# Cutting 125-row transfers into 120 rows and 5 rows in a graph-transformer layer

### Which function is being tuned?

```python
xn = layernorm(x)                                  # x: (1250, 1024)
# graph part
u = xn @ root + bias
for r in range(8):
    mask = (edge_type == r)
    sums = segment_sum(xn[src] * mask[:, None], dst, 1250)
    cnt = segment_sum(mask, dst, 1250)
    u = u + (sums / max(cnt, 1)[:, None]) @ weight[r]
z = concat([u, xn], 1) @ w_gate + b_gate
h = tanh(u) * z + xn * (1 - z)
# attention part: 16 heads, relu features of q and k, softmax over the heads of each row
a = attention(xn) @ Wo + bo
x2 = x + h + a
# one LSTM step from a zero state
i, g, o = sigmoid(l @ Wi.T + b_i), tanh(l @ Wc.T + b_c), sigmoid(l @ Wo_.T + b_o)   # l = layernorm(x2)
out = x2 + o * tanh(i * g)
```

### Which lines change?

Each transfer that SyncE issues for 125 rows becomes two, one of rows 0 to 119 and one of rows 120 to 124, both counted by the same semaphore, whose waits go from 16 to 32 for each transfer. The q and k products, 128 rows, share their semaphores with the others; they are issued as two times 64 rows. Transfers issued by GpSimd and ScalarE, weights and the attention's loads stay as they are.

```diff
+CUT = 120
+
+def copy_rows(eng, dst, src, done):
+    eng.dma_start(dst[0:CUT], src[0:CUT]).then_inc(done, 16)
+    eng.dma_start(dst[CUT:TT], src[CUT:TT]).then_inc(done, 16)
...
             def load_x(i):
                 tile, rows = group_rows(x_rows, i)
-                sp.dma_start(tile, rows).then_inc(x_landed[i], 16)
+                copy_rows(sp, tile, rows, x_landed[i])
 
             def store_xn(i):
...
-                sp.dma_start(rows, tile).then_inc(xn_stored, 16)
+                copy_rows(sp, rows, tile, xn_stored)
...
-                    dst, src = io["qkT"][f0:f0 + P, c0:c0 + cn], stage[g % 4][:, 0:cn]
-                sp.dma_start(dst, src).then_inc(stored[g % 4], 16)
+                    for r in range(2):
+                        rows = slice(r * HD, (r + 1) * HD)
+                        sp.dma_start(io["qkT"][f0 + r * HD:f0 + (r + 1) * HD, c0:c0 + cn], stage[g % 4][rows, 0:cn]
+                                     ).then_inc(stored[g % 4], 16)
+                    return
+                copy_rows(sp, dst, src, stored[g % 4])
 
             def load_root(w):
...
-                sp.dma_start(ust[w % 2][:, :], io["tm"][NPAD + w * TT:NPAD + (w + 1) * TT, :]
-                             ).then_inc(root_landed[w % 2], 16)
+                copy_rows(sp, ust[w % 2][:, :], io["tm"][NPAD + w * TT:NPAD + (w + 1) * TT, :], root_landed[w % 2])
 
             def store_u(w):
                 sp.wait_ge(u_evac, w + 1)
-                sp.dma_start(window_rows(w), ust[w % 2][:, :]).then_inc(u_stored[w % 2], 16)
+                copy_rows(sp, window_rows(w), ust[w % 2][:, :], u_stored[w % 2])
...
             for i, (a, b) in enumerate(U_PARTS):
-                sp.dma_start(u[:, a:b, :], u_rows[:, a:b, :]).then_inc(u_landed[i], 16)
+                copy_rows(sp, u[:, a:b, :], u_rows[:, a:b, :], u_landed[i])
...
-                    sp.dma_start(dst[t % 2][:, :], src).then_inc(t_landed[t % 2][j], 16)
+                    copy_rows(sp, dst[t % 2][:, :], src, t_landed[t % 2][j])
...
-                sp.dma_start(y[t % 2][:, :], io["x2"][t * TT:(t + 1) * TT, :]).then_inc(x2_landed[t % 2], 16)
+                copy_rows(sp, y[t % 2][:, :], io["x2"][t * TT:(t + 1) * TT, :], x2_landed[t % 2])
```

More of the change, by code:

```diff
@@ L264, in wait_stage_free @@
             if g >= 4:
-                eng.wait_ge(stored[g % 4], 16 * (g // 4))
+                eng.wait_ge(stored[g % 4], 32 * (g // 4))
         def rounds_of(eng):
@@ L307, in store @@
                     f0 = m * D + (4 * h + dd) * P
-                    dst, src = io["qkT"][f0:f0 + P, c0:c0 + cn], stage[g % 4][:, 0:cn]
-                sp.dma_start(dst, src).then_inc(stored[g % 4], 16)
+                    for r in range(2):
[4 more added lines that the diff above has]
+                copy_rows(sp, dst, src, stored[g % 4])
             def load_root(w):
                 if w >= 2:
-                    sp.wait_ge(u_stored[w % 2], 16 * (w // 2))
+                    sp.wait_ge(u_stored[w % 2], 32 * (w // 2))
                 else:
@@ L317, in load_root @@
                     g = plan.first[16 + h] + w
-                    sp.wait_ge(stored[g % 4], 16 * (g // 4 + 1))
-                sp.dma_start(ust[w % 2][:, :], io["tm"][NPAD + w * TT:NPAD + (w + 1) * TT, :]
-                             ).then_inc(root_landed[w % 2], 16)
+                    sp.wait_ge(stored[g % 4], 32 * (g // 4 + 1))
+                copy_rows(sp, ust[w % 2][:, :], io["tm"][NPAD + w * TT:NPAD + (w + 1) * TT, :], root_landed[w % 2])
             def store_u(w):
                 sp.wait_ge(u_evac, w + 1)
-                sp.dma_start(window_rows(w), ust[w % 2][:, :]).then_inc(u_stored[w % 2], 16)
+                copy_rows(sp, window_rows(w), ust[w % 2][:, :], u_stored[w % 2])
             load_x(0)
@@ L348, in _ @@
                 store_u(w)
-            sp.wait_ge(xn_stored, 16 * len(GROUPS))
+            sp.wait_ge(xn_stored, 32 * len(GROUPS))
             sp.wait_ge(pad_stored, 48)
             for s in range(4):
-                sp.wait_ge(stored[s], 16 * len(range(s, n_units, 4)))
+                sp.wait_ge(stored[s], 32 * len(range(s, n_units, 4)))
             for s in range(2):
-                sp.wait_ge(u_stored[s], 16 * (NT // 2))
+                sp.wait_ge(u_stored[s], 32 * (NT // 2))
             n = rounds_of(sp)
@@ L419, in _ @@
             for s in range(4):
-                pool.wait_ge(stored[s], 16 * (2 * R * NT // 4))
+                pool.wait_ge(stored[s], 32 * (2 * R * NT // 4))
             for c in range(NC):
@@ L488, in _ @@
                     if t == 6:
-                        act.wait_ge(xn_stored, 16 * (len(GROUPS) - 1))
+                        act.wait_ge(xn_stored, 32 * (len(GROUPS) - 1))
                     split_hi(act, 1, t - 6)
                 if t == NT - 1:
-                    act.wait_ge(xn_stored, 16 * len(GROUPS))
+                    act.wait_ge(xn_stored, 32 * len(GROUPS))
                     act.dma_start(edges[:, :, :], io["edges"]).then_inc(edges_landed, 16)
@@ L521, in statistics @@
             def statistics(i):
-                dve.wait_ge(x_landed[i], 16)
+                dve.wait_ge(x_landed[i], 32)
                 for t in GROUPS[i]:
@@ L638, in add_root @@
                 dve.wait_ge(agg_done, CAP * (w + 1))
-                dve.wait_ge(root_landed[w % 2], 16 * (w // 2 + 1))
+                dve.wait_ge(root_landed[w % 2], 32 * (w // 2 + 1))
                 ut = ust[w % 2][:, :].rearrange("p (b x) -> p b x", b=2)
@@ L677, in _ @@
                     for s in range(2):
-                        dve.wait_ge(u_stored[s], 16 * (NT // 2))
+                        dve.wait_ge(u_stored[s], 32 * (NT // 2))
                     co.link(dve.tensor_scalar(k["rank"][:, :], k["rank"][:, :], float(-CAP * P), None, ALU.add))
@@ L1180, in wait_u @@
             part = next(i for i, (a, b) in enumerate(U_PARTS) if a <= t < b)
-            eng.wait_ge(u_landed[part], 16)
+            eng.wait_ge(u_landed[part], 32)
         @block.sync
@@ L1219, in _ @@
                 for j in range(2):
-                    pool.wait_ge(t_landed[t % 2][j], 16 * (t // 2 + 1))
+                    pool.wait_ge(t_landed[t % 2][j], 32 * (t // 2 + 1))
                 pool.tensor_tensor(xx, xx, xn_t[t % 2][:, :], ALU.add).then_inc(xx_step, 1)
@@ L1306, in _ @@
                 for j in range(3):
-                    dve.wait_ge(t_landed[t % 2][j], 16 * (t // 2 + 1))
+                    dve.wait_ge(t_landed[t % 2][j], 32 * (t // 2 + 1))
                 if t == NT - 1:
@@ L1532, in normalise @@
             def normalise(t):
-                dve.wait_ge(x2_landed[t % 2], 16 * (t // 2))
+                dve.wait_ge(x2_landed[t % 2], 32 * (t // 2))
                 dve.tensor_scalar(y[t % 2][:, :], y[t % 2][:, :], mv[:, t, 0:1], rstd[:, t:t + 1],
```

### What does the profiler show before the change?

The page is one execution under the profiler, slowest core; times in us unless marked ns, Lnnn a source line. Parts: engine busy times, 40 slices in busy tenths (PEclk is TensorE's granted clock), DMA queues, the critical chain, the costliest instruction groups (busy, mean ns, idle before and its releaser), DMA issues. The chain is left out here.

```text
span 2763.0 us, 30127 instructions
## 1 busy us (share of the span) xinstructions
PE 2575.4 (93%) x11940; PEld 2071.5 (75%) x11940; DVE 1082.4 (39%) x2162; ACT 716.6 (26%) x937; POOL 578.5 (21%) x535
## 2 busy tenths in 40 slices
PE   5799999999999999999999999699995599899998
PEld 4577777777777777888887777477774477677776
DVE  5244343433310013444456565244443354443323
ACT  2111111111111121344343343444442120122211
POOL 0000000000277711222234333232210240100101
PEclk9899999999999999999999999699997799999999
DMA  4322222222223234566677765333333432431202
GB/s 156 138 76 75 72 75 92 85 74 73 75 78 105 83 120 125 187 216 212 218 241 242 242 216 184 86 77 79 80 123 118 153 125 76 132 112 58 94 4 67
DMA packets 166857, 334.45 MB, mean 121 GB/s; under 512 B 56827, under 2 KB 93836, under 8 KB 162125
## 3 DMA queue, kind: packets, MB, share of 16 engines
q1 hardware_dynamic: 128491, 216.55, 23.7%
q0 software_dynamic: 38112, 115.90, 13.6%
q10 hardware_dynamic: 130, 0.27, 0.0%
HBM read 239.98 MB, written 92.69 MB: 120 GB/s over the span
## 5 line engine op out<-in xcount | busy, mean ns | idle before, releaser
L42 PE MATMUL p_ring<-p_whi,p_xT_hi 128*125 128x512 f32 x1760 | 704.9, 401 | 21.3 <-DVE p_xT_lo L541 20.1
L43 PE MATMUL p_ring<-p_wlo,p_xT_hi 128*125 128x512 f32 x1760 | 695.1, 395 | 0.0
L44 PE MATMUL p_ring<-p_whi,p_xT_lo 128*125 128x512 f32 x1760 | 694.5, 395 | 0.0
L42 PEld LDWEIGHTS p_ring<-p_whi,p_xT_hi 128*125 128x125 f32 x1760 | 327.4, 186 | 99.8 <-DVE p_xT_lo L541 20.6
L44 PEld LDWEIGHTS p_ring<-p_whi,p_xT_lo 128*125 128x125 f32 x1760 | 327.6, 186 | 83.5
L43 PEld LDWEIGHTS p_ring<-p_wlo,p_xT_hi 128*125 128x125 f32 x1760 | 327.6, 186 | 77.6
L424 POOL DMA_INDIRECT p_grow<-mid_y,slot_row x180 | 218.7, 1215 | 518.7 <-PE p_ps_t L747 463.8
L380 DVE TENSOR_TENSOR p_wlo<-p_raw,p_whi 128x1024 fp32r<-128x1024 f32 x104 | 126.9, 1223 | 499.4 <-ACT p_whi L376 499.4
L461 ACT ACTIVATE p_stage<-p_ring 125x512 f32<-125x512 f32 x160 | 95.7, 598 | 762.0 <-PE p_ring L44 750.9
L626 DVE SCALAR_TENSOR_TENSOR p_glo<-p_grow,slot_rc,p_ghi 128x1024 fp32r<-128x1024 f32 x180 | 230.6, 1281 | 142.0 <-ACT p_ghi L471 141.5
L471 ACT ACTIVATE p_ghi<-p_grow,slot_rc 128x1024 fp32r<-128x1024 f32 x180 | 202.2, 1146 | 269.5 <-PE p_ps_t L747 136.0
(11 more groups left out here) (189 smaller groups left out, 3375.7 us busy)
## 6 DMA issues: line engine op xcount, KB each, us to landing
p_raw<-in_w SPq DMA_DIRECT2D x26, 2048.0 KB, 10.4
mid_y<-p_stage SPq DMA_DIRECT2D x160, 250.0 KB
raw<-in_w SPq DMA_DIRECT2D x10, 2048.0 KB, 9.9
mid_tm<-p_stage SPq DMA_DIRECT2D x60, 250.0 KB
a_qk<-mid_qkT SPq DMA_DIRECT2D x20, 512.0 KB, 5.1
a_v<-mid_tm SPq DMA_DIRECT2D x160, 64.0 KB, 2.3
mid_qkT<-p_stage SPq DMA_DIRECT2D x32, 250.0 KB
mid_attnT<-a_att SPq DMA_DIRECT2D x10, 512.0 KB, 3.3
```

Of the source, the lines that this page charges most:

```text
L42: nc.tensor.matmul(out, a[0], b[0], start=first, stop=False)
L43: nc.tensor.matmul(out, a[0], b[1], start=False, stop=False)
L44: return nc.tensor.matmul(out, a[1], b[0], start=False, stop=last)
```

### What were the times without the change?

| | |
|---|---|
| time, median of 3 runs | 2768.81 us (2767.93 to 2769.94) |
| profiled execution | 2764.92 us, span 2763.0 us |
| TensorE matmuls | 2575.4 us busy, 93% of the span |
| VectorE / ScalarE / GpSimd | 39% / 26% / 21% |
| DMA | 334.45 MB, mean 121 GB/s |

### What was predicted before the run?

TensorE was taken to bound most of the span, waiting at stage borders for 125-row transfers. Gains of 8, 20.1, about 14, 27.7, about 4 and 1 us, together 75 us, gave 2694 us, range 2676 to 2720.

### Faster or slower?

The edit saved 2.5% of the run time.

| | before | after |
|---|---|---|
| time, median | 2768.77 us (4 runs, 2767.93 to 2769.94) | 2697.88 us (4 runs, 2697.05 to 2698.51) |
| ratio | | 0.9746 (95% interval 0.9732 to 0.9759) |
| profiled execution, span | 2764.92 us, 2763.0 us | 2697.95 us, 2696.2 us |
| TensorE busy / idle in the span | 2575.4 us / 187.6 us | 2568.3 us / 127.9 us |

The kernel became 70.9 us faster between the medians. Of the 66.8 us, 59.7 us are idle time of TensorE that went, and 7.1 us are busy time.

What follows compares the result with a forecast made beforehand.

Steps and rivals of the forecast that it cites:

- the large piece of each transfer runs on three times as many DMA engines: 125-row transfers at stage borders: 5 is the largest divisor of 125 up to 16, for 120 it is 15.
- the gain lies at the borders: TensorE waits at stage borders for 125-row transfers: 28.0, 20.1, 27.7 and 27.7 us; elsewhere transfers can't matter.
- The rival: At border transfers: 120 rows also on five engines, some ten second pieces under 1 us each, about 2776 us; slower: 0.02.
- The sum: Gains over start, first product step, update, projection to attention and last stage: together 75 us.
- the two large terms of the update: In the update: about 14 of the 27.7 us for u, and all of the other 27.7 us.
- first normalised x: At the start: a 1000 KB group of x falls from 7.8 us to 2.6; 8 of 28.0 us gained.
- stores of normalised rows, first product step: First product step: the 20.1 us wait falls away, since the stores no longer lag.
- u for the update: Update: loads of u, 5 MB, fall from about 40 us to 13, gaining about 14 of 27.7 us.
- split of u, held by the gate's tiles: Update: all 27.7 us go, as the gate tiles land before they are needed.
- between projection and attention: Between projection and attention: the u store and reload give about 4 us.
- other waits: Of these the forecast named the last stage, with a gain of 1 us.
- the size of the rate in the update: Transfers of 125 rows: three times 131 GB/s, about 390 GB/s, less where HBM or other transfers share it.

### Why was the prediction right, and where its sum was off?

The prediction was 2694 us, in a range of 2676 to 2720; the measured time is 2697.9 us.

**The main cause of the measured 70.9 us is that the large piece of each transfer runs on three times as many DMA engines, which shortens the waits of TensorE at the borders between stages: of the 66.8 us between the two profiled spans, 59.7 us are idle time of TensorE that went.** This was predicted and is shown. With 115 and 10 rows, so the same number of transfers, the kernel took 2764.2 us against 2766.3 us for the kernel before the change in that session: 115 has no divisor above 5 up to 16, and the DMA share stayed at 3 tenths. With 100 and 25 rows it took 2715.3 us, and the share in the update's loads was 0.64 of 16, that is 10 engines; with 120 and 5 rows it was 0.94, that is 15 engines, while normalised rows were stored, and 1.01 in the update. The Trainium skill, page "DMA: Bandwidth & Descriptors", section "Why a DMA increments its semaphore by 16 and not by 1", says that a transfer runs on the largest number of engines up to 16 that divides the slowest dimension of both sides. The shares of 0.32, 0.64 and 0.94 agree.

**That the gain lies at the borders** was predicted and is shown. With only x, the normalised rows, u and the update's tiles cut, the kernel took 2708.9 us, 2.11% off the kernel before against 2.54% for the whole change.

**The rival**, that 120 rows would go to five engines as well and the second pieces would cost some 7 us, is refuted by the DMA share: 8 or 9 tenths while normalised rows are stored, against 3 before.

**The sum** of 75 us came out 4 us too large against the medians and 8 us against the two profiled spans. That it is so near is partly luck: the two large terms of the update were 19.4 us too large, and waits and busy time that it put at little or nothing gave 14 us more than it said. Idle time of TensorE, from the two profiled spans:

| term | before | after | forecast gain | gain |
|---|---|---|---|---|
| first normalised x | 28.0 us | 22.0 us | 8 us | 6.0 us |
| stores of normalised rows, first product step | 20.1 us | 0 | 20.1 us | 20.1 us |
| u for the update | 27.7 us | 21.0 us | 14 us | 6.7 us |
| split of u, held by the gate's tiles | 27.7 us | 12.1 us | 27.7 us | 15.6 us |
| low weights of the update | 8.8 us | 4.2 us | none | 4.6 us |
| between projection and attention | 18.6 us | 15.1 us | 4 us | 3.5 us |
| other waits | 46.4 us | 43.2 us | 1 us | 3.2 us |
| TensorE's busy time | 2575.4 us | 2568.3 us | none | 7.1 us |

The gains add up to 66.8 us, the distance between the spans; 10.3 us of idle time, the same in both, appear as no wait of TensorE.

**The step that failed is the size of the rate in the update**, "three times the rate, about 390 GB/s". The prediction added "less where HBM or other transfers share it", but its sum took the full rate, 13 us for 5 MB. The engines in use tripled, the rate did not: in 15 us of the update's loads, from 16 us after the first load of u is issued, it went from 131 to 199 GB/s, so each engine fell from 26 GB/s, with 5 of them, to 13, with 15. The 5 MB of u and the first tiles therefore landed later than in the sum, and the terms for u and for the gate's tiles gave 22.3 us in place of 41.7. The attention output's loads, which run beside the first of them, are little of it: with those issued later the rate was still 203 GB/s, the waits for u and for its split were 3.3 us shorter together, and the time was the same within its interval (ratio 0.9744 against 0.9746). The cut itself seems to have a part in it: with 7 rows to an engine, as 105 and 20 or 112 and 13 rows, the rate was 232 and 233 GB/s in one profile of each. The kernel with 112 and 13 rows took 2687.7 us (ratio 0.9717), some 8 us less than the change; that with 105 and 20 rows can't be told from the change in its time (0.9737). What holds the engines at that level, the memory or the write side, wasn't tried and stays open.

**What the sum left out** came to its help. TensorE was busy for 7.1 us less with the same 11940 matmuls. The trace shows its clock: from 60 to 150 us, a stretch with a wait of 19.2 us, the mean granted clock was 0.89 before; after the change, without the wait, it was 1.00 from 27 to 130 us. In the 15 us that begin 16 us after the first load of u the mean is 0.76, where before it was 0.50, the lower of the clock's two levels (1.2 GHz). That fewer waits gave the 7.1 us is read from these rows, and in the kernel cut at 115 rows, whose waits stand as before, TensorE was busy for 2576.2 us; no run took it apart further. The stretch of the kernel before comes first and that of the changed kernel second; the last three columns are the granted clock, the DMA share and GB/s, and the third number is TensorE's busy time.

```profile
60.00:150.00 90.00, 69.87 (x311) 55.94 (x310) 27.45 (x50) 16.36 (x23) 0.00 (x0) 0.89 0.33 125
```

```profile
27.00:130.00 103.00, 103.00 (x473) 83.26 (x474) 48.99 (x88) 24.23 (x34) 0.00 (x0) 1.00 0.48 142
```

### What carries over to other kernels?

When the DMA share sits on a plateau well below full while something waits for the transfers, divide: here 3 tenths of 16 was 5 engines, the largest divisor of 125, and a cut at 120 or 112 rows gave 2.5 to 2.8% of the whole time, while a cut at 115 gave 0.1%. Price the gain at the waits of the engine that bounds the kernel, one by one, and not at the transfers: most of the stores that were cut lay under busy matmuls. And don't multiply the rate by the engines: with three times as many it rose 1.5 times here in the stage that mattered.

### What did the runs show of the hardware that was not expected?

The rate of one DMA engine on rows of 4 KB fell as more engines ran: in the update's loads 26 GB/s with 5 busy (131 GB/s), 17 with 10 (166 GB/s) and 13 with 15 (199 GB/s). It isn't the number of busy engines alone: weight loads of 128 rows of 16 KB reached 411 GB/s in a slice of the changed kernel's first stage, and from 2098 to 2106 us, in the update, where mostly such rows were moved, the rate was 387 GB/s at a share of 0.95. Nor is it the same for every cut: 7 rows for each engine gave 232 GB/s (105 and 20 rows, by the divisors 15 engines) and 233 (112 and 13 rows, 16 engines), 8 rows gave 199 to 203 (120 and 5 rows, 15 engines). The share, 1.01 to 1.03 in all of these, doesn't tell 15 engines from 16, and which property of the 8 rows costs this wasn't found.
